# Projections of all batches before their columns, or batch by batch beside the next batch's products

### Which function is being tuned?

```python
ada = t_emb @ w_ada + b_ada                  # six rows of 256 for each batch
sh_msa, sc_msa, g_msa, sh_mlp, sc_mlp, g_mlp = jnp.split(ada, 6, axis=-1)
xn = layer_norm(logmap0(x))
xm = expmap0(xn * (1 + sc_msa) + sh_msa)     # logmap0(xm) is u with its norm clamped
q = _to_heads(plin(xm, w_q, b_q))            # plin: expmap0(logmap0(x) @ w + b)
k = _to_heads(plin(xm, w_k, b_k))            # _to_heads: rescaled, 16 heads of 16,
v = _to_heads(plin(xm, w_v, b_v))            # expmap0 head by head
qt, kt, vt = (logmap0(q), logmap0(k), logmap0(v))
attn = jax.nn.softmax(jnp.einsum('bhqd,bhkd->bhqk', qt, kt) / math.sqrt(HD), axis=-1)
...
```

### What was edited?

In `project_to_heads` the weights and the turned u are held as a high part (rounded to fp32r) and a low part (the rest, rounded), and each product is three fp32r products summed in PSUM (high by high, low weights by high u, high weights by low u) in place of a float32 product. VectorE reads the product out of PSUM, two banks at once, with the clamp's factor and the bias; ScalarE's copies go. Batch i's biases, squares and sums are put beside batch i+1's u, turning and products; the modulation rows that u does not need come behind the first u. Head factors are worked out here for batch 0 only; those of the other 12 tiles are worked out in `attend`, whose memset of V is cut in two halves and put later, and whose batch 1 is scaled and turned four groups later. The block's semaphores are allocated under `nc.cleanup_on_exit()` in place of one context each.

```diff
+def head_factors(columns, dve, ss, sums, root, tmp, out, meanwhile):
+    link, ask, answered, newton, _clamp, _count = columns
+    n = sums.shape[-1]
+    def by_head(t):
+        return t.rearrange("p n (t h) -> p (n t) h", h=H)
+    link(dve.tensor_reduce(sums[:, 0, :], by_head(ss), AX.X, ALU.add))
+    ask(dve.tensor_scalar(sums[:, 0, :], sums[:, 0, :], EPS2, None, ALU.max))
+    ask(dve.tensor_scalar(ss, ss, EPS2, None, ALU.max))
+    meanwhile()
+    newton(sums[:, 1, :], sums[:, 0, :], sums[:, 2, :])
+    link(dve.tensor_scalar(sums[:, 1, :], sums[:, 1, :], ATANH_MAX, 1.0, ALU.mult, ALU.min))
+    link(dve.tensor_scalar(sums[:, 1, :], sums[:, 1, :], TO_HEADS, None, ALU.mult))
+    newton(root, ss, tmp)
+    link(dve.scalar_tensor_tensor(by_head(out), by_head(root), ATANH_MAX,
+                                  sums[:, 1, :].unsqueeze(2).broadcast_to([P, n, H]), ALU.mult, ALU.min))
...
+                def turn_u(i):
                     for j in range(NT):
                         pe.wait_ge(u_ready, i * NT + j + 1)
                         if j >= 2:
-                            pe.wait_ge(u_copied, i * NT + j - 1)
+                            pe.wait_ge(u_low, i * NT + j - 1)
                         for k in range(2):
-                            mm = pe.transpose(PS[:, j % 2, k * P:k * P + P], U[:, j, k * P:k * P + P], ident[:])
+                            mm = pe.transpose(PS[:, 4 + j % 2, k * P:k * P + P], U[:, j, k * P:k * P + P], ident[:])
                         mm.then_inc(u_turned, 1)
-                    for j in range(NT):
-                        pe.wait_ge(u_copied, i * NT + j + 1)
-                        pe.wait_ge(raw_copied, i * NT + max(j - 1, 0) + 1)
-                        for a, z, bk in parts(j):
-                            for k in range(2):
-                                mm = pe.matmul(PS[:, bk, 0:z - a], UT[:, j, k, :], Wqkv[:, k, a:z],
-                                               start=(k == 0), stop=(k == 1))
-                        mm.then_inc(qkv_mm, 1)
+                def product(i, j):
+                    pe.wait_ge(u_low, i * NT + j + 1)
+                    if i * NT + j >= 2:
+                        pe.wait_ge(qkv_out, i * NT + j - 1)
+                    else:
+                        pe.wait_ge(ada_done, 8 + 2 * j)
+                    for a, z in ((0, 512), (512, 768)):
+                        for k in range(2):
+                            for wp, up in PRODUCTS:
+                                mm = pe.matmul(qkv_banks(j)[:, a:z], UT[up][:, i % 2, j, k, :], WP[wp][:, k, a:z],
+                                               start=(k == 0 and wp + up == 0), stop=(k == 1), skip_group_check=True)
+                    mm.then_inc(qkv_mm, 1)
+                turn_u(0)
+                pe.wait_ge(w_low, 1)
+                for i in range(B):
+                    product(i, 0)
+                    product(i, 1)
+                    if i + 1 < B:
+                        turn_u(i + 1)
+                    product(i, 2)
+                    product(i, 3)
...
+                act.wait_ge(loads, LOADS)
+                act.activation(WP[0][:], Wqkv[:], ACT.Copy).then_inc(w_high, 1)
                 norm_scalars(act, arrive, rsqrt, cols_done, c)
-                act.sem_inc(raw_copied, 1)
-                for i in range(B):
+                def square_u(i):
                     for j in range(NT):
                         act.wait_ge(u_ready, i * NT + j + 1)
-                        if j:
+                        if i + j:
                             act.wait_ge(u_ss, i * NT + j)
-                        act.activation(JKA[:], U[:, j, :], ACT.Square, accum_out=C[:, 7, bass.ds(i * NT + j, 1)]).then_inc(u_ss, 1)
+                        act.activation(JKA[:], U[:, j, :], ACT.Square, accum_out=C[:, 7, i * NT + j:i * NT + j + 1]).then_inc(u_ss, 1)
+                def copy_u(i):
+                    for j in range(NT):
                         act.wait_ge(u_turned, i * NT + j + 1)
-                        act.activation(UT[:, j, :, :].rearrange("p k t -> p (k t)"), PS[:, j % 2, 0:D], ACT.Copy).then_inc(u_copied, 1)
-                    act.wait_ge(u_ss, (i + 1) * NT)
-                    for j in range(NT):
-                        act.wait_ge(qkv_mm, i * NT + j + 1)
-                        for a, z, bk in parts(j):
-                            ins = act.activation(flat_qkv[:, bass.ds(i * NT + j, 1), a:z], PS[:, bk:bk + 1, 0:z - a], ACT.Copy)
-                        ins.then_inc(raw_copied, 1)
-                rsqrt(c(8), c(7), c(20))
+                        act.activation(UT[0][:, i % 2, j, :, :].rearrange("p k t -> p (k t)"), PS[:, 4 + j % 2, 0:D], ACT.Copy).then_inc(u_copied, 1)
+                def square_qkv(i, j):
+                    tile = i * NT + j
+                    act.wait_ge(qkv_out, tile + 1)
+                    if tile >= 2:
+                        act.wait_ge(sq_summed, tile - 1)
+                    act.activation(SQ[:, j % 2, :], flat_qkv[:, tile, :], ACT.Square).then_inc(qkv_sq, 1)
+                for j in range(NT):
+                    act.wait_ge(u_turned, j + 1)
+                    act.activation(UT[0][:, 0, j, :, :].rearrange("p k t -> p (k t)"), PS[:, 4 + j % 2, 0:D], ACT.Copy).then_inc(u_copied, 1)
+                square_u(0)
+                rsqrt(cb(8, 0), cb(7, 0), cb(20, 0))
                 for i in range(B):
-                    for j in range(NT):
-                        act.wait_ge(qkv_out, i * NT + j + 1)
-                        act.wait_ge(sq_summed, i * NT + max(j - 1, 0) + 1)
-                        act.activation(SQ[:, j % 2:j % 2 + 1, :], flat_qkv[:, bass.ds(i * NT + j, 1), :], ACT.Square).then_inc(qkv_sq, 1)
-                rsqrt(T3[:, 1, :], T3[:, 0, :], T3[:, 3, :])
-                rsqrt(HR[:], SSH[:], LT[:])
+                    if i + 1 < B:
+                        square_u(i + 1)
+                    square_qkv(i, 0)
+                    if i + 1 < B:
+                        rsqrt(cb(8, i + 1), cb(7, i + 1), cb(20, i + 1))
+                        copy_u(i + 1)
+                    for j in range(1, NT):
+                        square_qkv(i, j)
+                    if i == 0:
+                        rsqrt(T3[:, 1, :], T3[:, 0, :], T3[:, 3, :])
+                        rsqrt(HR[:], SSH[:], LT[:])
...
+                def modulation(n, b):
+                    dve.wait_ge(ada_mm, n * B + b + 1)
+                    dve.tensor_tensor(ada[:, b, :, :].rearrange("p m d -> p (m d)")[:, n * 512:n * 512 + 512], PS[:, ada_bank(n, b), :],
                                       bias_ada[:, n * 512:n * 512 + 512], ALU.add).then_inc(ada_done, 1)
-                for g in range(4):
-                    modulation(g)
-                norm_columns(dve, columns, c, BS, MV)
-                for g in range(4, 12):
-                    modulation(g)
-                dve.wait_ge(ada_done, 3 * B)
-                for m in (1, 4):
-                    dve.tensor_scalar(ada[:, :, m, :], ada[:, :, m, :], 1.0, None, ALU.add).then_inc(cond_ready, 1)
-                dve.wait_ge(cond_ready, 3)
-                for i in range(B):
+                def modulated(i):
+                    if i:
+                        dve.wait_ge(u_turned, i * NT)
+                        dve.wait_ge(u_ss, i * NT)
                     for j in range(NT):
-                        tile = bass.ds(i * NT + j, 1)
-                        u = U[:, j:j + 1, :]
-                        dve.scalar_tensor_tensor(u, X[:, tile, :], MV[:, 0, tile], ada[:, bass.ds(i, 1), 1, :],
+                        tile = i * NT + j
+                        dve.scalar_tensor_tensor(U[:, j, :], X[:, tile, :], MV[:, 0, tile:tile + 1], ada[:, i, 1, :],
                                                  ALU.subtract, ALU.mult).then_inc(centred, 1)
                     for j in range(NT):
-                        tile = bass.ds(i * NT + j, 1)
-                        u = U[:, j:j + 1, :]
-                        dve.wait_ge(centred, i * NT + j + 1)
-                        dve.scalar_tensor_tensor(u, u, C[:, 18, tile], ada[:, bass.ds(i, 1), 0, :],
+                        tile = i * NT + j
+                        dve.wait_ge(centred, tile + 1)
+                        dve.scalar_tensor_tensor(U[:, j, :], U[:, j, :], C[:, 18, tile:tile + 1], ada[:, i, 0, :],
                                                  ALU.mult, ALU.add).then_inc(u_ready, 1)
-                    dve.wait_ge(u_turned, (i + 1) * NT)
+                def low_u(i):
+                    for j in range(NT):
+                        dve.wait_ge(u_copied, i * NT + j + 1)
+                        dve.tensor_tensor(UT[1][:, i % 2, j, :, :].rearrange("p k t -> p (k t)"), PS[:, 4 + j % 2, 0:D],
+                                          UT[0][:, i % 2, j, :, :].rearrange("p k t -> p (k t)").bitcast(F32), ALU.subtract).then_inc(u_low, 1)
+                def ask_rows(i):
                     dve.wait_ge(u_ss, (i + 1) * NT)
```

(152 more changed lines are left out.)

### What does the profiler show before the change?

The page is one execution under the profiler, slowest core; times in us unless marked ns, Lnnn a source line. Parts: engine busy times, 40 slices in busy tenths (PEclk is TensorE's granted clock), DMA queues, the critical chain, the costliest instruction groups (busy, mean ns, idle before and its releaser), DMA issues. The chain is left out here.

```text
span 2297.2 us, 77518 instructions
## 1 busy us (share of the span) xinstructions
PE 2049.2 (89%) x31937; PEld 1654.9 (72%) x31937; DVE 1569.7 (68%) x8474; ACT 843.2 (37%) x2961; POOL 9.3 (0%) x6
## 2 busy tenths in 40 slices
PE   5639981892599999999999999999899999989998
PEld 2312330782499999999999999999787777768887
DVE  4364558546688888888888888887745555665665
ACT  1447663446222222222222222222212221255664
POOL 0000001000000000000000000000000000000000
PEclk8859995896555555555555555555589999999999
DMA  2000001000100000000000000000100000012220
GB/s 100 0 7 1 1 1 48 1 1 1 52 13 13 13 8 13 13 13 9 13 13 13 9 13 13 9 4 4 31 10 1 1 1 1 1 39 73 93 91 37
DMA packets 25594, 44.57 MB, mean 19 GB/s; under 512 B 4244, under 2 KB 17172, under 8 KB 24984
## 3 DMA queue, kind: packets, MB, share of 16 engines
q1 hardware_dynamic: 25240, 39.62, 5.2%
HBM read 37.52 MB, written 2.10 MB: 17 GB/s over the span
## 5 line engine op out<-in xcount | busy, mean ns | idle before, releaser
L1264 PE MATMUL gate_sums<-reset_parts,u_parts 128*128 128x4 f16 x6144 | 280.7, 170 | 2.7 <-DVE reset_parts L1446 1.1
L1264 PE MATMUL gate_sums<-fresh_parts,u_parts 128*128 128x4 f16 x6144 | 279.6, 170 | 1.9 <-DVE fresh_parts L1460 0.4
L1264 PEld LDWEIGHTS gate_sums<-fresh_parts,u_parts 128*128 128x128 f16 x6144 | 236.4, 106 | 51.3 <-DVE fresh_parts L1463 1.4
L1244 PE MATMUL gate_sums<-x_parts,w_x_parts 128*128 128x64 bf16 x2304 | 268.0, 231 | 0.0
L1264 PEld LDWEIGHTS gate_sums<-reset_parts,u_parts 128*128 128x128 f16 x6144 | 238.1, 106 | 27.7 <-DVE reset_parts L1446 4.5
L1264 PE MATMUL gate_sums<-state_parts,u_parts 128*128 128x4 f16 x6144 | 254.1, 168 | 0.0
L1321 ACT ACTIVATE r_gate<-gate_sums 128x8 f32<-128x8 f32 x512 | 90.7, 177 | 443.1 <-PE gate_sums L1264 443.1
L1264 PE MATMUL gate_sums<-kept_parts,u_parts 128*128 128x4 f16 x6144 | 246.3, 168 | 0.0
L1264 PEld LDWEIGHTS gate_sums<-state_parts,u_parts 128*128 128x128 f16 x6144 | 222.2, 105 | 0.0
L1264 PEld LDWEIGHTS gate_sums<-kept_parts,u_parts 128*128 128x128 f16 x6144 | 203.8, 105 | 16.7
L1326 ACT ACTIVATE candidate<-gate_sums 128x8 f32<-128x8 f32 x512 | 90.6, 177 | 216.4 <-PE gate_sums L1264 216.4
(11 more groups left out here) (424 smaller groups left out, 3999.9 us busy)
## 6 DMA issues: line engine op xcount, KB each, us to landing
e_weights_raw<-in_l SPq DMA_DIRECT2D x16, 1024.0 KB, 7.5
next_weights<-in_l SPq DMA_DIRECT2D x28, 256.0 KB, 2.6
x_tokens<-in_x SPq DMA_DIRECT2D x1, 2048.0 KB, 12.2
ff_out<-in_l SPq DMA_DIRECT2D x2, 1024.0 KB, 6.3
next_raw<-in_l SPq DMA_DIRECT2D x2, 1024.0 KB, 6.7
out_t<-xt SPq DMA_DIRECT2D x2, 1024.0 KB, 3.9
w_ada_sb<-in_l SPq DMA_DIRECT2D x1, 1536.0 KB, 6.8
w_qkv_sb<-in_l SPq DMA_DIRECT2D x1, 768.0 KB, 13.7
```

The source lines that it names most:

```text
L1244: pe.matmul(gate(half, g)[:, :, m, :], Wx[:, wp, k, w], XP[:, half, xp, k, :].rearrange("p (t b) -> p t b", b=B), start=False, stop=False, ...
L1264: mm = pe.matmul(out[:, m, :], U[:, u, k, w], parts[:, part, k, :], start=False, stop=last, skip_group_check=True)
```

### What were the times without the change?

| | us |
|---|---|
| median of three runs (lowest, highest) | 2300.36 (2298.64, 2300.95) |
| profiled execution | 2299.0 |
| its span | 2297.2 |

### What did the forecast say?

VectorE was to set the projections' pace: loop from 53 us, three batches of 16, head factors 4.5, last batch 8.5, near 114 us; 3 for low clock made 117 against 139.4, 22 less. Forecast 2279 us, between 2271 and 2288.

### Faster or slower?

Run time went down by 1.2%.

The changed kernel takes 2271.71 us (median of four runs, 2270.69 to 2272.57) against 2300.49 us before: 28.8 us less, a ratio of 0.9876 with a 95% interval of 0.9859 to 0.9893. The forecast was 2279 us, 21.4 us less, with a range of 2271 to 2288. The profiled execution after took 2270.97 us, its span 2269.2 us.

A forecast was written before the change was run, and what follows sets the result against it.

The forecast's parts named there:

- the rounded products would be worth little: Projections: three rounded products take 0.68 us where four passes took 0.85; a batch's products fall from about 10.4 to 8.3 us, beside VectorE.
- a batch would take some 16 us: Projections' loop: VectorE sets the pace with 13.9 us of work a batch, near 16 with waits for the turning chain.
- The same five terms: VectorE's work per batch: writes of u 3.3 us, bias rows 4.0, sums 3.8, low parts about 1.7, short columns 1.1.
- products at the low clock: Projections' block: gaps let TensorE's clock fall, as soon after products stop (0.63 there); 3 us added.
- 117 us for the block's end: Projections' block: ends near 114 us, 117 with the low clock, against 139.4 before, so 22 us less.
- the loop started: Projections: VectorE was to enter its loop over the batches near 53 us.
- batch 0's head factors: Projections' block: 4.5 us, added to three batches of 16 us and a last batch of 8.5.
- the two terms named: Start: six modulation additions leave the way (3.7 us), the weights' split adds 1.8; u near 43 us instead of 46.5.
- Attention was to lose 1 us: Attention: the twelve remaining tiles' head factors put some 2 us on ScalarE, of which half may show.
- Taking the memset from attention's head brings nothing: Attention's head: no gain from moving the memset, since VectorE waits there for the bias DMA.
- The rival in which the clock stays low: Projections: tiles take 4.2 us, TensorE paces batches at 21 us, block ends near 143, kernel 2304 us; slower had 0.02.

### Why was the prediction right, and why the kernel gained more than forecast?

**The main cause.** In the kernel before, VectorE waited through the projections and then worked alone on biases, sums of squares and head factors; the change puts the second part into the first. Over the projections' block VectorE's idle time fell from 47.7 to 15.1 us while its work rose by 6.7 us, and the block became 25.9 us shorter. The new order with float32 products, unsplit, took 2273.36 us against 2300.47 for the kernel before: 27.1 us of the 28.8. Two parts of it were undone on the changed kernel, one at a time. With the later tiles' head factors back in the block, and not beside attention's first scores, the kernel took 2278.56 us, 6.9 us more; with six modulation rows written ahead of the first u, and not behind it, it took 2275.27 us, 3.6 us more. The rest, some 17 us by difference, is each batch's biases, squares and sums beside the next batch's products. It holds ScalarE's copies out of PSUM too, which the change leaves out and which no run parts from the order.

**That the rounded products would be worth little** held. Put alone into the old order they took 2298.95 us, a ratio of 0.9996 (0.9987 to 1.0006): each tile saved about 0.5 us of TensorE, and the high and low parts cost about as much on the way. They are not needed in the new order either, where without them VectorE enters its loop over the batches 3.9 us earlier and then waits longer: its waits for products rise from 6.1 to 19.2 us, and the kernel takes 1.7 us more.

**That a batch would take some 16 us** held: from its u to what follows its last sums the three batches took 16.4, 16.4 and 16.7 us. What they are made of did not hold. The forecast gave VectorE 13.9 us of work a batch and some 2 us of waits for the chain that turns u. VectorE was busy for 12.9, 12.8 and 12.8 us of them. It waited 5.3 us in all for ScalarE's high parts, which was about right, and 5.2 us for products. The same five terms (writes of u, bias rows, sums, low parts, short columns), taken from one batch's rows after the change, come to 13.4 and not 13.9. The 0.6 us between 13.4 and 12.8 is counted twice in such a sum, since the record of one operation overlaps the start of the next: u's row from 71.95 lasts 1.67 us, and its successor starts at 73.54. Of single operations, the subtraction that gives the weights' low part took 1.76 us. The Trainium skill's page "VectorE: DVE Perf Modes", in its section on the TRN2 errata, gives a float32 add of two tensors of N columns as (N+151)/0.96 ns, which makes an estimate of 1757 ns for its 1536 columns. The trace agrees.

**The low clock was charged too little and VectorE's work too much.** The forecast took 48 us for three batches and 3 us more for products at the low clock, 51 us, and so 117 us for the block's end. The batches took 49.6 us with the low clock in them, and the block ended at 113.6. In TensorE's gaps the granted clock fell to 0.58 and 0.66 in two stretches of 10 us. With unread products in these gaps it stayed at 1.00 there, VectorE's waits for products fell from 6.1 to 2.8 us, the three batches took 45.3 us, and attention's first scores came 4.3 us earlier. So the low clock cost 4.3 us where 3 were charged, and without it the batches took 45.3 us where 48 were charged; VectorE's work in them was 38.6 us and not 41.7. That the sum came within 1.4 us of the trace is in part luck, since the two errors have opposite signs. Two other terms were too large as well: the loop started at 51.8 us and not 53, and batch 0's head factors took 3.8 us (68.19 to 71.95) and not 4.5. The three (1.4, 1.2 and 0.7 us) are the 3.4 us between 117 and 113.6.

**The first u came near 43 us as forecast, but not by the two terms named.** Six modulation rows less (3.7 us) and the weights' split (1.8 us) would make 44.6 out of 46.5. The first write of u began 3.7 us earlier (40.82 against 44.47). The missing 1.8 us come from two things more that the change does: two of the remaining modulation rows are added where VectorE had waited 0.60 us twice for ScalarE's roots, and one of two scalings of the rows (0.65 us) now comes behind the first u.

**Attention was to lose 1 us and gained 2.2.** The forecast charged it with half of some 2 us of roots that the later head factors put on ScalarE (1.8 us in the trace). Whether they cost anything isn't resolved: with these factors put back the block grew by 7.3 us and the kernel by 6.9, but its four executions spread from 2276.05 to 2282.70 us. The 2.2 us go with TensorE's clock and not with the new order of attention. With that order alone in the kernel before, attention's stretch stayed at 180.3 us (180.4 before), while a kernel with unchanged attention behind slightly shifted projections ran it in 178.1 us. In 12 us of this same code the granted clock was 0.86 in one and 1.00 in the other. So these 2.2 us hang on how the clock ran in the two traces that are compared, and no run shows them to be the change's doing.

**Taking the memset from attention's head brings nothing** held. The load of the output bias ended last there before and after; the first scaled tile came 7.3 us after the block's end before (146.73 against 139.41) and 7.6 us after it now (121.28 against 113.64).

The two terms, 3.4 us at the block and 3.2 us in attention, are the 6.6 us by which the profiled spans' gain of 28.0 us passes the forecast of 21.4, apart from a few tenths of either sign. The medians' gain of 28.8 us passes it by 7.4. The rival in which the clock stays low and TensorE paces every batch with 21 us did not come about: the clock was at 0.90, 0.70 and 0.80 in the three batches, and at 1.00 in the last.

### What carries over to other kernels?

Where an engine waits in one stage and works alone in the next, add up its busy time over both before looking at any single instruction: here 70 us of work lay in 118 us, and that gap, not the cost of the products, held the gain. Making one engine's instructions cheaper at the cost of work on its partner moves the limit from one to the other when both are near the pace; measure it by itself. A forecast that adds up an engine's operations has to be checked term by term and not by its sum: here too much work and too cheap a low clock nearly cancelled. Short chains of dependent columns are worth moving to where the engine has nothing to do.

### What did the runs show of the hardware?

- Unchanged attention code ran in 178.1 or 180.4 us, with the same 2.2 us of idle TensorE at the start of a stretch whose granted clock was 1.00 in one trace and 0.86 in another (full clock 2.4 GHz, the low level 1.2 GHz). Over the eight traces of this study attention took 178.1 to 178.6 us in four and 180.3 to 180.5 us in four, in either order of attention. Among the four shorter ones is the kernel with unread products (178.6 us): its clock fell in the same part of attention as in the four longer ones (0.89 in 15 us there, 1.00 in the change), but it had entered attention at a higher clock (0.87 in the first 15 us, 0.73 in the change). The Trainium skill's page "TensorE: Matmul & The Clock Gate", in its section "What's actually happening", says that the monitor's window runs freely, so that the moment of a change varies from run to run. The traces agree in that the same code ran at either clock; that a shifted start is what moved it, no run here shows.
- 4.3 us won ahead of attention with the unread products were 1.1 us by the recurrent layer: a gain seen in one stage of one trace isn't yet a gain of the kernel.
- The bias row over 768 columns took 1.02 us from two PSUM banks and 1.01 us from SBUF, so the copies that ScalarE made before bought these rows nothing.
